# Quantising the feed-forward weights in three pieces spread over attention steps 2 to 7 of a cross-attention and FP4 feed-forward kernel

## The chip, the core and the metric

The kernel runs on one core of a Trainium2 chip. The metric is the device time of one execution in microseconds (us). A core has a matrix engine (TensorE, in the rows PE, its weight loads PEld), a vector engine (VectorE, DVE), an activation engine (ScalarE, ACT), a general engine (GpSimd, POOL) and a queue for transfers (SyncE, SP). Each runs its own list of instructions in order, and they wait for one another on semaphores.

## What is computed

The input x is 64 batches of 64 tokens of width 128. A cross-attention over a context (8 heads of 16) is added to it, then a gated feed-forward layer whose activations and weights are rounded to FP4 in blocks of 16. Cut to what matters:

```
def fp4_quant_dequant(x):                       # blocks of 16 along the last dim
    scale = max(max|xb| / 6, 1e-12)
    xn = xb / scale
    q = _GRID[searchsorted(_MID, |xn|)] * sign(xn) * scale

def fp4_linear(x, w):
    return einsum('bsk,nk->bsn', fp4_quant_dequant(x), fp4_quant_dequant(w))

x = x + xattn(ctx, layernorm(x), mask, ...)     # softmax(q k) v, then W_out
h = silu(fp4_linear(y, w_gate)) * fp4_linear(y, w_up)      # y = layernorm(x), width 128 to 352
x = x + fp4_linear(h, w_down)                   # 352 to 128
```

The three weight matrices are the same for every token, so they are quantised once.

## The kernel before

The 4096 tokens are cut into 8 groups of 512 (NG = 8, each of 4 tiles of 128 tokens). The first half of the program runs attention steps k = 0 to 8; each is a software pipeline over four stages, so that step k works on group k (normalising x, the projections of k, q and v), on group k-1 (scores, row maxima, exponentials, transposes of the probabilities, their sums), on group k-2 (attention times values, output projection) and on group k-3 (residual, second layer norm, quantisation of the activations). The second half is the feed-forward layer in 32 tiles. The order on every engine is written out by hand in an `attn_step(k)` of its own.

On PE a step begins with the mask matmuls of the scores (L984) and the scores (L992), then attention (L1018), spreading of reciprocals (L1028), the transposes of xn (L1035), the k projection (L1043), the maxima subtracted (L999), the q projection (L1049), transposes of probabilities (L1006) around the v projection (L1055), and the output projection (L1064, L1065). `v_project` waits for `qm_ok`, which is DVE's `q_masked` (L709, tile q_m), since q and v use the same PSUM bank.

On DVE a step k runs `x2_add` (L753, written to x_all), `stats2` (L679, L684), four row maxima (L717), `update` (L747), `minus_max` (L726), `block_max` (L759, tile am), `q_masked` (L709), the sums (L735) with `block_reciprocal` (L765) between them, reciprocals (L741), `stats1` of group k+2 (L679, L684), and `s3_round` (L770 and L774, tiles u and r), which rounds the activations of group k-3 and needs ACT's `y2_abs` (L532, tile a).

On POOL a step runs `rstd2_of` (L271 to L274: tiles ve, nm, rs) on the results of `stats2`, `xn2_of` (L284, tile xn), which `block_max` waits for, `xq_of`, `scales2_of`, `add_bias` (L299), `y_of` (L311), `expand_reciprocals` (L304), and `rstd1_of` (L261 to L267) on the results of `stats1`.

The weights lie in one tile w_all of 88 blocks of 16, that is 128 x 1408 values: blocks 0 to 31 are w_gate, 32 to 63 w_up, 64 to 87 w_down. Their quantisation goes through these pieces:

- DVE finds block maxima and inverse scales in step 1, POOL multiplies by them (wq_y, step 1).
- ACT takes absolute values (wq_a, L582) in step 2, in two halves of 704.
- DVE rounds in two instructions per piece: `weights_round_up` (L792) makes wq_u from wq_a and wq_y, in two halves, in step 2 ahead of `q_masked`; `weights_round_down` (L797) works on all 1408 at once at the end of step 2.
- POOL multiplies by the scales (L379), four instructions of 352 at the end of step 3, ahead of `rstd1_of(5)`.
- PE transposes gate, up and down at the ends of steps 4, 5 and 6 into the bank of the attention output (`weight_transpose`, L1074 and L1079), and ACT copies them out one step later (`weight_evac`, L537 and L539) before `attend` uses the bank again.

In step 8 and after, `gate_up(0)` needs the first two, `down` the third.

## Time and profile before

| | us |
|---|---|
| median of 3 runs | 200.22 (200.19 to 201.27) |
| the profiled execution, its own time | 199.75 |
| its span in the trace | 198.0 |
| PE busy, share of the span | 93% |
| DVE busy, share of the span | 90% |
| POOL busy, share of the span | 72% |
| ACT busy, share of the span | 67% |
| granted PE clock, all 40 slices | 0.9 or more |
| start of attention steps 2 / 8 | 24.71 / 101.73 |

The profiled execution is one of its own, and its time is the span and 1.75 us around it. Busy shares are means over stages with different limits. A row of the timeline gives the start, the time from there to the end of the group of like instructions, the engine, the line, what is written and read, the count, and in brackets how long the engine had been idle and what ended that.

### The profile page before, as it was taken

Reading aid. Unit: us, or ns where it says so; the run is one execution under the profiler, and the core shown is the slowest. Engines: PE = TensorE matmul, PEld = TensorE weight load, DVE = VectorE, ACT = ScalarE, POOL = GpSimd, SP = SyncE. Lnnn points to the kernel's source line nnn. Section 1 sums busy time; section 2 is a strip of 40 time slices with the busy share of each in tenths; the row PEclk is TensorE's granted clock in tenths of the full one; section 3 lists DMA queues with packets and bytes.
Section 4 is the critical chain, followed back from the end, with each engine's and each line's share of the span. In section 5 each row is a group of like instructions: output and inputs, shape, how many; then the busy total and the mean of one; then the engine's idle time right before and its main releaser. Section 6 shows DMA issues by size and latency. Waiting matters only on the chain.

```text
span 198.0 us, 5829 instructions
## 1 busy us (share of the span) xinstructions
PE 183.7 (93%) x2097; PEld 141.4 (71%) x2097; DVE 178.1 (90%) x391; ACT 131.9 (67%) x280; POOL 142.9 (72%) x209
## 2 busy tenths in 40 slices
PE   5989998999989999999997999689999998999884
PEld 5665775869739778597685876367777776778784
DVE  6559899999979999979979998999999989999981
ACT  3075998959777789698876945475566482665661
POOL 6360884578998795873928487797999975876791
PEclk9999999999999999999999999999999999999999
DMA  5899970400200000000000000000101010101005
GB/s 196 256 263 352 370 228 7 157 7 22 87 3 2 3 3 0 5 0 3 5 0 3 5 0 0 0 0 7 53 0 53 3 53 0 53 3 56 0 2 162
DMA packets 13699, 12.00 MB, mean 61 GB/s; under 512 B 790, under 2 KB 10590, under 8 KB 13670
## 3 DMA queue, kind: packets, MB, share of 16 engines
q1 hardware_dynamic: 13086, 11.23, 17.9%
q10 hardware_dynamic: 584, 0.39, 0.6%
q8 instruction: 17, 0.28, 0.6%
q14 instruction: 12, 0.10, 0.2%
HBM read 9.52 MB, written 2.10 MB: 59 GB/s over the span
## 4 chain that ended last, share of the span: by engine, by line
PE 47%; POOL 22%; DVE 14%; issue 12%; ACT 2%; POOLq 0%; DVEq 0%; ACTq 0%
PE bank L1055 6%; PE bank L1146 5%; POOL wq_y L395 5%; PE bank L1043 5%; POOL hq L410 3%; POOL xn L284 3%; PE bank L1114 3%; PE bank L1111 3%; PE bank L1126 3%; DVE den L735 3%; PE bank L1049 2%; PE a_pair L1006 2%; PE bank L1152 2%; PE bank L1018 2%; PE bank L992 2%
## 5 line engine op out<-in xcount | busy, mean ns | idle before, releaser
L1146 PE MATMUL bank<-wdT,hT 128*128 128x128 f32 x186 | 26.4, 278 | 1.7 <-issue 0.8
L1111 PE MATMUL bank<-guT,xqT 128*128 128x352 f32 x64 | 24.5, 464 | 1.8 <-DVE hh L865 1.8
L1146 PEld LDWEIGHTS bank<-wdT,hT 128*128 128x128 f32 x186 | 23.2, 191 | 3.1 <-issue 1.9
L1114 PE MATMUL bank<-guT,xqT 128*128 128x352 f32 x64 | 24.2, 459 | 0.0
L410 POOL TENSOR_TENSOR hq<-wq_u,sch 128x704 f32<-128x704 f32 x15 | 21.2, 1413 | 3.6 <-DVE wq_u L891 3.5
L395 POOL TENSOR_TENSOR wq_y<-hh,ivh 128x704 f32<-128x704 f32 x15 | 21.1, 1407 | 3.0 <-ACT ivh L630 2.3
L735 DVE TENSOR_REDUCE den<-prob 128x8 f32<-128x512 f32 x32 | 19.8, 664 | 0.0
L1055 PE MATMUL bank<-wsT,cT 128*128 128x128 f32 x128 | 17.0, 277 | 1.6 <-DVE q_m L709 1.6
L624 ACT COPY hT<-bank 128x384 f32<-128x384 f32 x32 | 15.2, 474 | 5.1 <-PE bank L1126 5.1
L1126 PEld LDWEIGHTS bank<-ident,hq 128*128 128x128 f32 x96 | 12.0, 141 | 7.4 <-issue 2.9
L1126 PE MATMUL bank<-ident,hq 128*128 128x128 f32 x96 | 15.9, 274 | 1.5 <-POOL hq L410 0.9
L1055 PEld LDWEIGHTS bank<-wsT,cT 128*128 128x128 f32 x128 | 15.5, 192 | 2.3 <-DVE q_m L709 2.1
L865 DVE TENSOR_TENSOR hh<-bank,mask_bc 128x352 f32<-128x352 f32 x32 | 15.9, 496 | 1.3 <-ACT mask_bc L548 0.7
L1114 PEld LDWEIGHTS bank<-guT,xqT 128*128 128x128 f32 x64 | 12.1, 190 | 6.9 <-ACT mask_bc L548 0.3
L548 ACT ACTIVATE mask_bc<-bank 128x352 f32<-128x352 f32 x32 | 14.7, 459 | 3.0 <-PE bank L1111 2.6
L508 ACT ACTIVATE k_bd<-bank,bk_of,head_of 128x512 f32<-128x512 f32 x16 | 12.4, 781 | 5.7 <-PE bank L1043 5.7
L1043 PE MATMUL bank<-cT,wsT 128*128 128x512 f32 x32 | 16.1, 620 | 0.1
L611 ACT ACTIVATE a_pair<-wq_y 128x704 f32<-128x704 f32 x15 | 11.5, 766 | 6.3 <-DVE wq_u L891 4.0
L873 DVE TENSOR_REDUCE amh<-hh 128x44 f32<-128x748 f32 x16 | 14.9, 928 | 0.4
L284 POOL TENSOR_SCALAR xn<-x_all,nm,rs 128x128 f32<-128x128 f32 x32 | 13.9, 449 | 0.8
L679 DVE BATCH_NORM_STATS2 st<-x_all 128x6 f32<-128x128 f32 x64 | 13.6, 275 | 0.7 <-DMA x_all<-in_x 0.5
L891 DVE SCALAR_TENSOR_TENSOR wq_u<-a_pair,mask_bc 128x704 f32<-128x704 f32 x15 | 13.4, 891 | 0.5
(138 smaller groups left out, 507.3 us busy)
## 6 DMA issues: line engine op xcount, KB each, us to landing
cT<-in_ctxT SPq DMA_DIRECT2D x8, 512.0 KB, 5.2
x_all<-in_x SPq DMA_DIRECT2D x8, 256.0 KB, 6.7
mask_bc<-in_mask_rows SPq DMA_DIRECT2D x8, 256.0 KB, 6.5
out_y<-mask_bc SPq DMA_DIRECT2D x7, 256.0 KB, 2.2
wsT<-in_WsT ACTq DMA_DIRECT2D x1, 256.0 KB, 4.9
out_y<-mask_bc SPq DMA_DIRECT2D x1, 192.0 KB, 2.0
w_all<-in_wg SPq DMA_DIRECT2D x1, 176.0 KB
w_all<-in_wu SPq DMA_DIRECT2D x1, 176.0 KB
```

Source lines behind the costliest of these rows:

```text
L284: last = nc.gpsimd.tensor_scalar(xn2[:, j * NB_X:(j + 1) * NB_X, :].rearrange("p n k -> p (n k)"), x_all[:, n, :], nm2[:, n:n + 1], rs2[:, ...
L395: nc.gpsimd.tensor_tensor(yh[i][:, :, :], hh[i][:, :, 0:BLK], ivh[i][:, :].unsqueeze(2).to_broadcast([P, 2 * NB_H, BLK]), ALU.mult).then_i ...
L410: nc.gpsimd.tensor_tensor(hq[i][:, :, 0:I].rearrange("p t (n k) -> p t n k", k=BLK), rh[i][:, :, :].rearrange("p (t n) k -> p t n k", t=2) ...
L624: nc.scalar.copy(hT[n % 2][:, :, :].rearrange("p c t -> p (c t)"), t_bank[place % 2][:, 0:IP]).then_inc(t_ok, 1)
L735: nc.vector.tensor_reduce(den[:, :, p, :], prob[g % 2][p][:, :, :].rearrange("r j (e s) -> r j e s", e=2), AX.X, ALU.add).then_inc(sum_ok, 1)
L865: nc.vector.tensor_tensor(hh[u % 2][:, t * NB_H:(t + 1) * NB_H, 0:BLK], gu_bank[(2 * n + 1) % 3][:, 0:I].rearrange("p (n k) -> p n k", k=BLK),
L1043: last = nc.tensor.matmul(w1[:, :], wsT[:, c, 0:D], cT[g % 4][:, c, :], start=(c == 0), stop=(c == 1))
L1055: last = nc.tensor.matmul(w0[:, j * P:(j + 1) * P], cT[g % 4][:, c, j * P:(j + 1) * P], wsT[:, c, D:2 * D], start=(c == 0), stop=(c == 1))
L1111: nc.tensor.matmul(gu_bank[2 * n % 3][:, 0:I], xqT[g % 2][:, t], guT[:, 0, :], start=True, stop=True).then_inc(pe_g, 1)
L1114: nc.tensor.matmul(gu_bank[(2 * n + 1) % 3][:, 0:I], xqT[g % 2][:, t], guT[:, 1, :], start=True, stop=True).then_inc(pe_u, 1)
L1126: last = nc.tensor.transpose(t_bank[place % 2][:, c * P:(c + 1) * P], hq[u % 2][:, n % 2, c * P:(c + 1) * P], ident[:, :])
L1146: last = nc.tensor.matmul(bank[:, j * P:(j + 1) * P], hT[n % 2][:, c, :], wdT[:, c, :], start=(c == 0), stop=(c == 2))
```

## The change

All edits are in the quantisation of the weights. The two halves and the whole become three pieces: 32 blocks (gate, 512 values), 32 blocks (up, 512) and 24 blocks (down, 384). ACT's absolute values stay in step 2, now three instructions. DVE rounds up piece 0 ahead of `q_masked` of step 2 and piece 1 at the end of step 2; it rounds down piece 0 at the end of step 3 and piece 1 at the end of step 5, each ahead of `s3_round`; it rounds piece 2 up and down at the end of step 6. POOL's product is one instruction a piece, at the very end of steps 4, 5 and 6, behind `rstd1_of`. PE's transposes move to the ends of steps 5, 6 and 7, each waiting for its own piece only, and ACT's copies to steps 6, 7 and 8.

```
-        w_halves = (slice(0, WALL // 2), slice(WALL // 2, WALL))
+        w_thirds = (slice(0, WBLK // 2), slice(WBLK // 2, WBLK), slice(WBLK, WALL))
...
+            def weights_product(c):
+                b = w_thirds[c]
+                pool.wait_ge(wr_ok, c + 1)
+                nc.gpsimd.tensor_tensor(w_all[:, b, :], wq_u[:, b, :],
+                                        wq_nsc[:, b].unsqueeze(2).to_broadcast([P, b.stop - b.start, BLK]),
+                                        ALU.mult).then_inc(wq_ok, 1)
...
-                if k == 3:
-                    pool.wait_ge(wr_ok, 1)
-                    for b in range(0, WALL, WALL // 4):
-                        w = slice(b, b + WALL // 4)
-                        nc.gpsimd.tensor_tensor(w_all[:, w, :], wq_u[:, w, :],
-                                                wq_nsc[:, w].unsqueeze(2).to_broadcast([P, WALL // 4, BLK]),
-                                                ALU.mult).then_inc(wq_ok, 1)
                 if on(g1 + 2) and k > 1:
                     rstd1_of(g1 + 2)
+                if 0 <= k - 4 < 3:
+                    weights_product(k - 4)
...
-                if 0 <= k - 5 < 3:
-                    weight_evac(k - 5)
+                if 0 <= k - 6 < 3:
+                    weight_evac(k - 6)
...
-                        for b in w_halves:
+                        for b in w_thirds:
                             nc.scalar.activation(wq_a[:, b, :], wq_y[:, b, :], ACT.Abs, scale=MAGIC).then_inc(wa_ok, 1)
...
                 if k == 2:
-                    weights_round_up()
+                    weights_round_up(0)
                 if on(g1):
                     q_masked(g1)
...
                 if k == 2:
-                    weights_round_down()
+                    weights_round_up(1)
+                if k == 3:
+                    weights_round_down(0)
+                if k == 5:
+                    weights_round_down(1)
+                if k == 6:
+                    weights_round_up(2)
+                    weights_round_down(2)
...
-                past(pe, w_sb, min(g - 2, 3))
+                past(pe, w_sb, min(g - 3, 3))
...
-                pe.wait_ge(wq_ok, 4)
-                pe.wait_ge(av_ok, c + 3)
+                pe.wait_ge(wq_ok, c + 1)
+                pe.wait_ge(av_ok, c + 4)
...
-                if 0 <= k - 4 < 3:
-                    weight_transpose(k - 4)
+                if 0 <= k - 5 < 3:
+                    weight_transpose(k - 5)
```

How the order on the engines moves, at three places. The line numbers below L300 are the same in both; further down those of the changed kernel are 7 to 10 higher in POOL's and PE's parts and 2 to 3 higher in DVE's up to its `weights_round_down`.

DVE, end of step 2 and beginning of step 3, before: the rounding up stands ahead of q_m, the rounding down ahead of x_all.

```order
L726 TENSOR_TENSOR prob<-a_pair,mx 128x512
L792 SCALAR_TENSOR_TENSOR wq_u<-wq_a,wq_y 128x704 x2
L709 SCALAR_TENSOR_TENSOR q_m<-bank,b_kvq,mask_bc 128x512
L735 TENSOR_REDUCE den<-prob 128x4x2 x4
L741 RECIPROCAL rden<-den 128x32
L679 BN_STATS st<-x_all 128x6 x4
L684 BN_AGGR mv<-st 128x2 x4
L797 SCALAR_TENSOR_TENSOR wq_u<-wq_a,wq_u 128x1408
L753 TENSOR_TENSOR x_all<-bank,x_all 128x512
```

The same place of DVE with the change.

```order
L728 TENSOR_TENSOR prob<-a_pair,mx 128x512
L794 SCALAR_TENSOR_TENSOR wq_u<-wq_a,wq_y 128x512
L711 SCALAR_TENSOR_TENSOR q_m<-bank,b_kvq,mask_bc 128x512
L737 TENSOR_REDUCE den<-prob 128x4x2 x4
L743 RECIPROCAL rden<-den 128x32
L681 BN_STATS st<-x_all 128x6 x4
L686 BN_AGGR mv<-st 128x2 x4
L794 SCALAR_TENSOR_TENSOR wq_u<-wq_a,wq_y 128x512
L755 TENSOR_TENSOR x_all<-bank,x_all 128x512
```

One piece of 512 is now ahead of q_m and one ahead of x_all, where 1408 values each were.

DVE, end of step 6, with the change: before, L741 was followed by L770 at once.

```order
L743 RECIPROCAL rden<-den 128x32
L794 SCALAR_TENSOR_TENSOR wq_u<-wq_a,wq_y 128x384
L800 SCALAR_TENSOR_TENSOR wq_u<-wq_a,wq_u 128x384
L772 SCALAR_TENSOR_TENSOR u<-a,y 128x512
L776 SCALAR_TENSOR_TENSOR r<-a,u 128x512
L755 TENSOR_TENSOR x_all<-bank,x_all 128x512
```

Both roundings of the third piece stand ahead of the rounding of the activations.

POOL, end of step 3 and beginning of step 4, before.

```order
L304 COPY rden_bc<-rden 128x512
L379 TENSOR_TENSOR w_all<-wq_u,wq_nsc 128x352 x4
L261 TENSOR_SCALAR ve<-mv 128x4
L262 TENSOR_SCALAR nm<-mv 128x4
L264 TENSOR_TENSOR rs<-ve,minus_half 128x4
L267 TENSOR_TENSOR nb<-nm,rs 128x4
L271 TENSOR_SCALAR ve<-mv 128x4
```

POOL, end of step 4 and beginning of step 5, with the change (the end of step 5 reads alike).

```order
L311 COPY rden_bc<-rden 128x512
L261 TENSOR_SCALAR ve<-mv 128x4
L262 TENSOR_SCALAR nm<-mv 128x4
L264 TENSOR_TENSOR rs<-ve,minus_half 128x4
L267 TENSOR_TENSOR nb<-nm,rs 128x4
L298 TENSOR_TENSOR w_all<-wq_u,wq_nsc 128x512
L271 TENSOR_SCALAR ve<-mv 128x4
L272 TENSOR_SCALAR nm<-mv 128x4
L274 TENSOR_TENSOR rs<-ve,minus_half 128x4
L284 TENSOR_SCALAR xn<-x_all,nm,rs 128x128 x4
```

The product now stands between the last instruction of `rstd1_of` and the first of `rstd2_of`; nothing stands there in step 3 any more, and in step 6, where no `rstd1_of` is left, the product (128x384) follows rden_bc at once.

## Rows read from the trace of the kernel before

**Rows 1.** The page, part 1: busy us, share of the span, instructions of each engine

```profile
PE 183.7 (93%) x2097; PEld 141.4 (71%) x2097; DVE 178.1 (90%) x391; ACT 131.9 (67%) x280; POOL 142.9 (72%) x209
```

**Rows 2.** Timeline of PE: start, length, ...; first mask matmul of steps 2, 3, 4, 5, 7, 8

```profile
24.71 0.39 PE L984 MATMUL bank<-neg_mask,sel 2*128 2x512 bf16 x2 [0.37 <-ACT probT L527]
...
38.00 0.39 PE L984 MATMUL bank<-neg_mask,sel 2*128 2x512 bf16 x2
...
50.19 0.39 PE L984 MATMUL bank<-neg_mask,sel 2*128 2x512 bf16 x2
...
64.54 0.39 PE L984 MATMUL bank<-neg_mask,sel 2*128 2x512 bf16 x2
...
89.54 0.39 PE L984 MATMUL bank<-neg_mask,sel 2*128 2x512 bf16 x2
...
101.73 0.39 PE L984 MATMUL bank<-neg_mask,sel 2*128 2x512 bf16 x2
```

**Rows 3.** Timeline of PE inside steps 2, 3 and 4

```profile
33.36 1.16 PE L1055 MATMUL bank<-wsT,cT 128*128 128x128 f32 x8 [0.60 <-DVE q_m L709]
...
44.66 1.14 PE L1006 MATMUL bank<-ident,prob 128*128 128x128 f32 x8
...
45.64 1.06 PE L1055 MATMUL bank<-wsT,cT 128*128 128x128 f32 x8
...
53.05 0.30 PE L1018 MATMUL bank<-probT,val 128*32 128x64 f32 x4 [0.31 <-issue]
...
57.45 1.14 PE L1006 MATMUL bank<-ident,prob 128*128 128x128 f32 x8
...
59.59 1.16 PE L1055 MATMUL bank<-wsT,cT 128*128 128x128 f32 x8 [1.00 <-DVE q_m L709]
```

**Rows 4.** Timeline of DVE, steps 2 to 8

```profile
29.88 2.76 DVE L792 SCALAR_TENSOR_TENSOR wq_u<-wq_a,wq_y 128x704 f32<-128x704 f32 x2
...
38.63 0.68 DVE L753 TENSOR_TENSOR x_all<-bank,x_all 128x512 f32<-128x512 f32 x1
...
50.41 1.16 DVE L774 SCALAR_TENSOR_TENSOR r<-a,u 128x512 f32<-128x512 f32 x1
...
51.49 0.68 DVE L753 TENSOR_TENSOR x_all<-bank,x_all 128x512 f32<-128x512 f32 x1
...
58.19 0.69 DVE L759 TENSOR_REDUCE am<-xn 128x32 f32<-128x512 f32 x1 [1.14 <-POOL xn L284]
...
65.04 0.68 DVE L753 TENSOR_TENSOR x_all<-bank,x_all 128x512 f32<-128x512 f32 x1
...
71.17 0.75 DVE L709 SCALAR_TENSOR_TENSOR q_m<-bank,b_kvq,mask_bc 128x512 f32<-128x512 f32 x1
...
88.68 0.69 DVE L770 SCALAR_TENSOR_TENSOR u<-a,y 128x512 f32<-128x512 f32 x1 [1.30 <-ACT a L532]
...
102.53 0.68 DVE L753 TENSOR_TENSOR x_all<-bank,x_all 128x512 f32<-128x512 f32 x1
```

**Rows 5.** Timeline of POOL, steps 2 to 5

```profile
29.96 1.93 POOL L299 TENSOR_TENSOR x_all<-x_all,b_out 128x512 f32<-128x512 f32 x1
...
49.04 3.92 POOL L379 TENSOR_TENSOR w_all<-wq_u,wq_nsc 128x352 f32<-128x352 f32 x4
...
61.33 1.06 POOL L311 TENSOR_TENSOR y<-xn,iv 128x512 f32<-128x512 f32 x1
...
63.73 0.72 POOL L261 TENSOR_SCALAR ve<-mv 128x4 f32<-128x4 f32 x1 [0.55 <-DVE mv L684]
...
64.53 0.64 POOL L262 TENSOR_SCALAR nm<-mv 128x4 f32<-128x4 f32 x1
...
66.24 0.20 POOL L267 TENSOR_TENSOR nb<-nm,rs 128x4 f32<-128x4 f32 x1
...
67.13 0.20 POOL L271 TENSOR_SCALAR ve<-mv 128x4 f32<-128x4 f32 x1 [0.69 <-DVE mv L684]
```

**Rows 6.** Timeline of ACT, step 2: absolute values of the weights

```profile
28.82 1.47 ACT L582 ACTIVATE wq_a<-wq_y 128x704 f32<-128x704 f32 x2
```

More of the change, by code:

```diff
@@ L786, in weights_scales, with weights_round_up, weights_round_down @@
                 nc.vector.reciprocal(wq_iv[:, :], wq_up[:, :]).then_inc(wiv_ok, 1)
-            def weights_round_up():
+            def weights_round_up(c):
+                b = w_thirds[c]
                 dve.wait_ge(wy_ok, 1)
-                for i, b in enumerate(w_halves):
-                    dve.wait_ge(wa_ok, i + 1)
-                    nc.vector.scalar_tensor_tensor(out=wq_u[:, b, :], in0=wq_a[:, b, :], scalar=FLOOR * MAGIC,
-                                                   in1=wq_y[:, b, :], op0=ALU.max, op1=ALU.add).then_inc(wu_ok, 1)
-            def weights_round_down():
-                dve.wait_ge(wu_ok, 2)
-                nc.vector.scalar_tensor_tensor(out=wq_u[:, :, :], in0=wq_a[:, :, :], scalar=FLOOR * MAGIC,
-                                               in1=wq_u[:, :, :], op0=ALU.max, op1=ALU.subtract).then_inc(wr_ok, 1)
+                dve.wait_ge(wa_ok, c + 1)
+                nc.vector.scalar_tensor_tensor(out=wq_u[:, b, :], in0=wq_a[:, b, :], scalar=FLOOR * MAGIC,
+                                               in1=wq_y[:, b, :], op0=ALU.max, op1=ALU.add).then_inc(wu_ok, 1)
+            def weights_round_down(c):
+                b = w_thirds[c]
+                dve.wait_ge(wu_ok, c + 1)
+                nc.vector.scalar_tensor_tensor(out=wq_u[:, b, :], in0=wq_a[:, b, :], scalar=FLOOR * MAGIC,
+                                               in1=wq_u[:, b, :], op0=ALU.max, op1=ALU.subtract).then_inc(wr_ok, 1)
             dve.wait_ge(c_id, 3)
```

## The prediction, made before the changed kernel was run

> **What bounds the kernel now.** The page's first part says that PE is busy 93% of the span and DVE 90% [rows 1], so neither has much room. What the change touches lies in the attention steps, so the view to read next is PE's timeline, and in it the starts of the steps [rows 2]. Step 3 takes 50.19 - 38.00 = 12.19 us and step 7 101.73 - 89.54 = 12.19. Steps 5 and 6 together take 89.54 - 64.54 = 25.00, 12.50 each: with the weight transposes at their end a step is 0.31 longer. Two steps stand out: step 2 with 13.29 and step 4 with 14.35.
>
> PE's timeline inside the steps says why [rows 3]. In an undisturbed step the v projection (L1055) starts 45.64 - 38.00 = 7.64 us after the masks. In step 2 it starts at 33.36, or 8.65 after, with 0.60 idle until q_m. In step 4 it starts at 59.59, or 9.40 after, with 1.00 idle until q_m. Part of that 1.76 is something else: L1006 starts 57.45 - 50.19 = 7.26 after the masks where step 3 has 44.66 - 38.00 = 6.66, and these 0.60 us come from a break among the L1018 matmuls that no engine explains ("issue", at 53.05). The wait for q_m is then 1.16.
>
> DVE's timeline says why q_m is late [rows 4]. In step 2 the rounding up takes 2.76 us right in front of it. In step 4 DVE stood still 1.14 us ahead of am, waiting for POOL's xn; and POOL's timeline shows the four products, 49.04 to 52.96, with `rstd1_of` and `rstd2_of` queued behind them [rows 5].
>
> The same view holds a warning. I measure DVE from one x_all to the next: 38.63 to 51.49 is 12.86, of which 0.47 is a u/r pair stretched (r took 1.16 where a like instruction takes 0.69); 51.49 to 65.04 less the 1.14 idle is 12.41. So DVE's own work in a step is 12.4 us, as much as PE's 12.19 to 12.50. A rounding instruction put into a step is not free.
>
> **The change, part by part.** I write X for the start of x_all (DVE) and M for the masks (PE). From the rows: am starts about X + 5.5 (71.17 less the 0.69 of am, less 65.04); q_m ends at X + 6.88; the next X comes 65.04 - 58.19 = 6.85 after am; q_m must be done by M + 7.6, or PE waits.
>
> *Step 2, absolute values.* Two instructions of 704 take 1.47 [rows 6]; three pieces have the same elements and one more start. The cost lies between nothing and half that pair, 0.73; as the elements stay the same I take 0.1. It is on the path, because the k copy and the exponentials follow on ACT.
>
> *Step 2, rounding up.* One piece of 512 (0.69, the price of u, which has this form and size [rows 4]) is done by 30.6, and q_m then waits for PE's projection, not the reverse. The step's surplus over 12.19 was 1.10. PE's idle time and the slower first pair behind it (1.16 against 1.06) make at least 0.70 of it, and 33.36 - 24.71 - 7.64 + 0.10 = 1.11 is the most. L1006 depends on ACT too, whose absolute values stay, so I take 0.85. Net 0.75: step 3 begins at 37.25. The second piece at the end of step 2 (0.65) fits, as DVE is about 1 us earlier there.
>
> *Step 3.* X moves from 0.63 behind M to level with it. q_m waits for PE's projection (about M + 6.6 = 43.85); from q_m to the next X is 6.85 - 0.6 = 6.25, and the rounding down adds 0.65: X = 50.75. PE takes its 12.19: M of step 4 is 49.45. DVE is 1.3 behind, as before.
>
> *Step 4.* No products ahead of xn: am at 56.25, q_m done at 57.65, and PE, with its 0.60 break (I keep it: the instructions up to there are the same), wants it at 57.7. The wait of 1.16 is gone, and 0.31 of transposes with it: from L1055 to the next M was 64.54 - 59.59 = 4.95, now 4.65. M of step 5 is 62.35, 2.2 earlier than before; X is 56.25 + 6.85 = 63.1.
>
> *Step 4, product of piece 0 on POOL.* It takes 1.06, the price of y, 512 values as well. It stands behind `rstd1_of(6)`. That sequence took from 63.73 to 66.44, 2.71 us, since its first two small instructions took 0.72 and 0.64 where 0.20 is usual: they started just after u and r did [rows 5]. The same meets it again at 61.75: done 64.45, product done 65.5. `rstd2_of` could have started 67.13 - 65.04 = 2.1 after X, at 65.2. So it is 0.3 late, and xn, am and q_m with it, as am starts as soon as xn is there.
>
> *Step 5.* q_m done at 63.1 + 6.9 + 0.3 = 70.3 against 70.0 on PE: wait 0.3, and 0.1 for the slower first pair. M of step 6 is 62.35 + 12.5 + 0.4 = 75.25. X is 63.1 + 0.3 + 12.35 + 0.65 (rounding down of piece 1) = 76.4.
>
> *Step 6.* q_m done at 83.3, PE wants it at 82.85: wait 0.45 and 0.1. M of step 7 is 75.25 + 12.5 + 0.55 = 88.3. Product 1 on POOL ends near 78.4, when `rstd2_of` may start at 78.5; I count nothing, at most 0.5. The two roundings of piece 2 (between 0.35 and 0.69 each, about 0.55 by size) go into the 1.30 that DVE stood idle here for ACT's a [rows 4], and fill it. But the product of piece 2 becomes ready as u and r come up. Here the rows show what happens when both engines read two operands from SBUF: in step 2 DVE's 2.76 and POOL's L299 (1.93, where y of the same size takes 1.06 [rows 5]) stretched each other, and r took 0.47 more beside the products. The collision costs between 0.47 and a whole product, 0.78 by size from the 1.06; I take 0.65. X is then about 89.4.
>
> The Trainium skill, "SBUF — State Buffer", section "Who interferes with whom", says that a VectorE instruction with two SBUF inputs and a GpSimd instruction that reads SBUF exclude each other for the whole instruction, whichever starts first. The rows of step 2 agree. By that rule r would wait out the whole product, and the result would be 0.1 to 0.2 later than with the 0.65 that I take.
>
> *Step 7.* q_m done at 96.3, PE wants it at 95.9: wait 0.4 and 0.1. L1055 starts near 96.4, before it was 89.54 + 7.64 = 97.2: 0.8 earlier. The transposes now at the end of this step cost PE 0.31, but in step 8 DVE's x_all stands at 102.53, 0.80 behind the masks at 101.73, so DVE leads there and they are covered; were they not, 0.31 is lost.
>
> *Sum.* Gained: 0.75 in step 2 and 1.2 in step 4. Given back: 0.4 in step 5, 0.55 in step 6, 0.5 in step 7. Net 0.5; the running figures say 0.8, since the 0.31 of transposes that leaves step 4 comes back where it is covered. I take 0.6. Nothing in the feed-forward half is edited, and all of it follows step 8. Own time of the execution 199.75 - 0.6 = 199.15; the median of the runs shown is 200.22, 0.47 above that execution, so 199.6.
>
> **The rivals.**
> 1. *Forecast, chance 0.50:* both stalls go, DVE and POOL give back two thirds. Gain 0.1 to 1.1, so 199.1 to 200.1.
> 2. *DVE's load alone comes back, chance 0.25:* `rstd1_of` slips through between u and r, so product 0 is done before `rstd2_of` may start, and product 2 misses r. Saved: 0.3 in step 5 and 0.65 in step 7. Gain 0.6 + 0.3 + 0.3 (half of the last is slack) = 1.2: 199.0. For it: DVE's order is fixed, POOL's only 0.3 late. Against: ve met u in step 4.
> 3. *All of it is gained, chance 0.08:* 0.75 + 1.2 and no new wait, 198.2; with 1.1 in step 2, 197.9. Against: DVE's 12.4 a step.
> 4. *Slower, chance 0.12:* products 0 and 1 push xn of steps 5 and 6 by their whole 1.06 each, since `rstd1_of` is held up by the added rounding too. Beyond the forecast that is 0.75 and 1.06: net 0.6 - 1.8 = -1.2, 201.4. It decides once POOL's nb of step 5 ends less than 1.06 ahead of DVE's second layer norm of group 3. Against: the three held instructions would need 3.5 us, not 2.7.
> 5. *No effect at all, chance 0.05:* the break at 53.05 or another one grows by what is won; 200.2.
>
> **How the numbers follow.** A measurement can tell about 1% (2.0 us) from no change. Faster than 198.2 is only the outer part of case 3 and a sliver of case 2: 0.07. Slower than 202.2 takes case 4 with another 0.8: 0.04. The rest, 0.89, is within 1%. The range of 8 in 10 goes from 198.4 to 200.9: it holds case 1, 2 and 5 and the near halves of 3 and 4, and the bounds of the unknown costs (0.73 for the absolute values, 0.5 for product 1).
>
> **What would show it.** Right: L1055 has no idle time for q_m in steps 2 to 4, and step 4 falls to about 12.9; steps 5, 6 and 7 grow to about 12.9 to 13.1, with L1055 waiting for q_m in each; am in step 5 waits for xn; in step 6 u or r takes over 1.1. Wrong: steps 5 to 7 keep 12.5, or POOL's ve after a product starts as soon as mv is there; a k copy of step 2 later by more than 0.2; a break in PE's stream of over 0.6 at another place.

## The result and the profile of the changed kernel

| | before | changed |
|---|---|---|
| median, us | 200.26 (16 runs, 199.79 to 201.27 and one of 1029.09) | 199.42 (16 runs, 198.84 to 200.52) |
| the profiled execution, its own time | 199.75 | 199.67 |
| its span | 198.0 | 197.9 |
| ratio of the times, 95% interval | | 0.9957, 0.9941 to 0.9972 |

The changed kernel is 0.4% faster, which is 0.86 us (0.56 to 1.18 from the interval). That is within 1%. The forecast was 199.6 us, and a saving of 0.6. Slow executions, such as the one of 1029.09 us and others over 1.5% above the fastest, are in none of the ratios, and of the one profiled execution among them (201.96 us, the run with all roundings in step 2) only step lengths are used, at a granted clock of 1.00. Part 1 of the changed kernel's page, against [rows 1], hardly moves, since the work is nearly the same and only its place is another:

```profile
PE 183.7 (93%) x2097; PEld 141.2 (71%) x2097; DVE 177.3 (90%) x394; ACT 132.2 (67%) x281; POOL 142.0 (72%) x208
```

The changed kernel's timeline of PE (start, length, engine, line, tiles, shapes, count, idle time and releaser) shows more. It has the first mask matmul of steps 2 to 8, as [rows 2] had of before, and between them the v projection L1065 (L1055 before), a break in step 4 and the last transposes:

```profile
25.51 0.39 PE L994 MATMUL bank<-neg_mask,sel 2*128 2x512 bf16 x2 [0.37 <-ACT probT L529]
...
33.39 1.06 PE L1065 MATMUL bank<-wsT,cT 128*128 128x128 f32 x8
...
37.93 0.39 PE L994 MATMUL bank<-neg_mask,sel 2*128 2x512 bf16 x2
...
50.12 0.39 PE L994 MATMUL bank<-neg_mask,sel 2*128 2x512 bf16 x2
...
53.43 0.30 PE L1028 MATMUL bank<-probT,val 128*32 128x64 f32 x4 [0.76 <-issue]
...
58.82 1.06 PE L1065 MATMUL bank<-wsT,cT 128*128 128x128 f32 x8
...
63.36 0.39 PE L994 MATMUL bank<-neg_mask,sel 2*128 2x512 bf16 x2
...
71.05 1.16 PE L1065 MATMUL bank<-wsT,cT 128*128 128x128 f32 x8
...
76.00 0.39 PE L994 MATMUL bank<-neg_mask,sel 2*128 2x512 bf16 x2
...
83.82 1.16 PE L1065 MATMUL bank<-wsT,cT 128*128 128x128 f32 x8
...
88.77 0.39 PE L994 MATMUL bank<-neg_mask,sel 2*128 2x512 bf16 x2
...
96.65 1.16 PE L1065 MATMUL bank<-wsT,cT 128*128 128x128 f32 x8
...
101.20 0.49 PE L1089 MATMUL bank<-ident,w_all 128*128 128x128 f32 x3
...
101.62 0.39 PE L994 MATMUL bank<-neg_mask,sel 2*128 2x512 bf16 x2
```

L1065 no longer waits for q_m in steps 2 and 4 (it did in [rows 3], 0.60 and 1.00), and its first pair there takes 1.06 again. In steps 5, 6 and 7 it now starts 7.69, 7.82 and 7.88 after the masks, where 7.64 is the undisturbed distance, and its first pair takes 1.16. The reader sees two full stalls replaced by three small ones.

The same on DVE, against [rows 4]. The timeline of the changed kernel's DVE in start-up and in steps 2 to 8:

```profile
11.46 0.88 DVE L681 BATCH_NORM_STATS2 st<-x_all 128x6 f32<-128x128 f32 x4 [2.08 <-DMA x_all<-in_x]
...
32.38 0.75 DVE L711 SCALAR_TENSOR_TENSOR q_m<-bank,b_kvq,mask_bc 128x512 f32<-128x512 f32 x1 [1.03 <-PE bank L1059]
...
38.04 0.69 DVE L755 TENSOR_TENSOR x_all<-bank,x_all 128x512 f32<-128x512 f32 x1 [0.43 <-PE bank L1075]
...
62.82 0.69 DVE L772 SCALAR_TENSOR_TENSOR u<-a,y 128x512 f32<-128x512 f32 x1 [0.17 <-ACT a L534]
...
69.67 0.67 DVE L761 TENSOR_REDUCE am<-xn 128x32 f32<-128x512 f32 x1
...
75.02 0.66 DVE L800 SCALAR_TENSOR_TENSOR wq_u<-wq_a,wq_u 128x512 f32<-128x512 f32 x1
75.59 0.68 DVE L772 SCALAR_TENSOR_TENSOR u<-a,y 128x512 f32<-128x512 f32 x1
...
86.64 0.49 DVE L794 SCALAR_TENSOR_TENSOR wq_u<-wq_a,wq_y 128x384 f32<-128x384 f32 x1
87.17 0.84 DVE L800 SCALAR_TENSOR_TENSOR wq_u<-wq_a,wq_u 128x384 f32<-128x384 f32 x1
87.94 0.68 DVE L772 SCALAR_TENSOR_TENSOR u<-a,y 128x512 f32<-128x512 f32 x1
88.65 1.21 DVE L776 SCALAR_TENSOR_TENSOR r<-a,u 128x512 f32<-128x512 f32 x1
89.79 0.68 DVE L755 TENSOR_TENSOR x_all<-bank,x_all 128x512 f32<-128x512 f32 x1
...
102.09 0.68 DVE L755 TENSOR_TENSOR x_all<-bank,x_all 128x512 f32<-128x512 f32 x1
```

In step 2 q_m waits for PE's projection by 1.03, so DVE leads. Am of step 5 (69.67) waits for nothing. At the end of step 6 two instructions are longer than their like: L800 with 0.84 and r with 1.21. And POOL, to be set beside [rows 5]:

```profile
62.75 0.20 POOL L261 TENSOR_SCALAR ve<-mv 128x4 f32<-128x4 f32 x1 [0.55 <-DVE mv L686]
63.03 0.54 POOL L262 TENSOR_SCALAR nm<-mv 128x4 f32<-128x4 f32 x1
...
64.79 1.06 POOL L298 TENSOR_TENSOR w_all<-wq_u,wq_nsc 128x512 f32<-128x512 f32 x1
66.27 0.20 POOL L271 TENSOR_SCALAR ve<-mv 128x4 f32<-128x4 f32 x1 [0.42 <-DVE mv L686]
...
86.79 0.81 POOL L311 COPY rden_bc<-rden 128x512 f32<-128x512 f32 x1 [0.21 <-DVE rden L743]
88.10 1.22 POOL L298 TENSOR_TENSOR w_all<-wq_u,wq_nsc 128x384 f32<-128x384 f32 x1 [0.49 <-DVE wq_u L800]
```

The product of piece 0 is done 0.42 before `rstd2_of` of step 5 can start. It is not in the way.

The absolute values, ACT's timeline, against [rows 6]:

```profile
29.61 1.56 ACT L584 ACTIVATE wq_a<-wq_y 128x512 f32<-128x512 f32 x3
```

Worked out from the starts of the masks and of x_all in each trace:

| step | 2 | 3 | 4 | 5 | 6 | 7 | x_all of step 8 after masks of step 2 |
|---|---|---|---|---|---|---|---|
| before | 13.29 | 12.19 | 14.35 | 12.49 | 12.51 | 12.19 | 77.82 |
| changed | 12.42 | 12.19 | 13.24 | 12.64 | 12.77 | 12.85 | 76.58 |

The last column is the one that counts, since everything behind it follows step 8: 1.24 us less. The traces bear this out: in all fourteen, of the kernel before, the changed one and the experiments below, DVE's last instruction (L904 before) starts 92.97 to 93.17 us after x_all of step 8. The profiled execution of the changed kernel hardly shows the 1.24 in its own time. Its steps begin at 25.51 instead of 24.71, since DVE waited 2.08 us in start-up for a transfer of x. And from DVE's last instruction to the end of the span, a stretch in which the last transfer of the output is under way, it took 2.76 us instead of 2.48. Over the fourteen traces this last stretch scatters between 2.4 and 4.4 us.

### The profile page after: what moved, and what is told of

The parts are those of the page before. It is cut to its first block, busy times and chain, and to the rows that moved or that the text cites. A ratio compares the mean times of both kernels' runs of the same rounds, so it can differ in the third digit from the quotient of the medians.

```text
span 197.9 us, 5833 instructions
## 1 busy us (share of the span) xinstructions
PE 183.7 (93%) x2097; PEld 141.2 (71%) x2097; DVE 177.3 (90%) x394; ACT 132.2 (67%) x281; POOL 142.0 (72%) x208
## 4 chain that ended last, share of the span: by engine, by line
PE 55%; POOL 17%; issue 11%; DVE 7%; DMA 4%; ACT 2%; SPq 1%; POOLq 0%; DVEq 0%; ACTq 0%
PE bank L1065 7%; PE bank L1156 5%; PE bank L1053 5%; POOL wq_y L397 5%; DMA x_all<-in_x 4%; POOL hq L412 3%; PE bank L1028 3%; PE bank L1124 3%; PE bank L1121 3%; PE bank L1016 3%; PE a_pair L1016 3%; PE bank L1136 3%; PE bank L1002 3%; PE bank L1059 3%; POOL xn L284 2%
## 5 line engine op out<-in xcount | busy, mean ns | idle before, releaser
L1065 PE MATMUL bank<-wsT,cT 128*128 128x128 f32 x128 | 17.2, 278 | 0.1
L1065 PEld LDWEIGHTS bank<-wsT,cT 128*128 128x128 f32 x128 | 15.5, 192 | 0.9 <-DVE q_m L711 0.6
```

The source lines that it names most:

```text
L1065: last = nc.tensor.matmul(w0[:, j * P:(j + 1) * P], cT[g % 4][:, c, j * P:(j + 1) * P], wsT[:, c, D:2 * D], start=(c == 0), stop=(c == 1))
```

## The experiments

Two theories were set against each other. **DVE's load**: a step of DVE is as long as one of PE, so that a stall of PE taken away comes back as soon as DVE carries the roundings elsewhere. **POOL's place**: what counts is only which small POOL instructions stand behind a product, or run into DVE's u and r. A third cause came up with the traces, the break in PE's stream. Step lengths and the last column are worked out as above. The size of a break is worked out from the first transposes of probabilities (L1006 before): in step 4 it is what they start later than 6.66 us after the masks, the distance in step 3. In step 2, where this distance holds ACT's absolute values too, it is the idle time of PE at its place. The median of the kernel before was 200.39, 200.55 and 200.59 us beside the three groups of runs, so compare the ratios to it and not the times.

### Half of the rounding up moved within step 2, products left as they were

On the kernel before:

```
-                for i, b in enumerate(w_halves):
+                for i, b in ((half, w_halves[half]),):
...
                 if k == 2:
-                    weights_round_up()
+                    weights_round_up(0)
...
                 if k == 2:
+                    weights_round_up(1)
                     weights_round_down()
```

> The kernel before, with only the second half of the rounding up moved from ahead of q_masked to the end of step 2. Theory 1 (DVE is as full as PE, so a rounding moved within its order turns up again): step 2 falls from 13.29 to about 12.45 us, but x_all of step 3 starts about 1.35 behind the masks and step 3 grows from 12.19 to about 12.95; step 4 keeps its stall behind POOL's products; time 0 to 0.2 below before. Rival (only what stands right ahead of q_m counts): step 3 keeps 12.19, time 0.85 below before.

Measured: 200.31 us, ratio 1.0001 (0.9976 to 1.0026). Step 2 is 12.88 with a break of 0.53 in it, step 3 is 12.97 instead of 12.19. PE's timeline of this kernel:

```profile
30.12 0.59 PE L1044 MATMUL bank<-cT,wsT 128*128 128x512 f32 x1 [0.53 <-issue]
...
45.91 1.16 PE L1056 MATMUL bank<-wsT,cT 128*128 128x128 f32 x8 [0.52 <-DVE q_m L709]
```

The wait for q_m left step 2 and turned up in step 3, because the roundings that now stand at the end of step 2, 0.86 and 1.63 us, pushed x_all to 1.45 behind the masks. X_all of step 8 comes 78.23 after the masks of step 2, 0.41 later than before, about as much as the break in step 2 made PE late there (its L1006 starts 7.35 after the masks, before it was 6.90). So moving this rounding within its step gained nothing. That speaks for DVE's load, where it exceeds what a step has free.

### All roundings in step 2, the products and transposes as in the change

```
                 if k == 2:
-                    weights_round_up(0)
+                    for c in range(3):
+                        weights_round_up(c)
...
                 if k == 2:
-                    weights_round_up(1)
-                if k == 3:
-                    weights_round_down(0)
-                if k == 5:
-                    weights_round_down(1)
-                if k == 6:
-                    weights_round_up(2)
-                    weights_round_down(2)
+                    for c in range(3):
+                        weights_round_down(c)
```

> The changed kernel with all DVE roundings back in step 2 (three pieces up ahead of q_masked, three down at its end); POOL's products and PE's transposes stay where the change puts them. Theory 1 (what steps 5 to 7 lose comes from DVE's roundings there): step 2 back to 13.3, step 4 stays near 12.8 to 13.3, steps 5, 6 and 7 each fall to 12.5; time within 0.3 of the changed kernel, and 0.6 to 0.9 below before. Rival (they lose to POOL's products and PE's later transposes): steps 5 to 7 keep 12.64, 12.77 and 12.85, time about 0.9 above the changed kernel, that is no gain over before.

Measured: 200.07 us, 0.9973 (0.9948 to 0.9998). Steps 2 to 7: 13.35 (with a break of 0.90), 12.29, 13.23, 12.65, 12.67, 12.51. The wait of step 4 goes without any spreading of DVE's roundings: step 4 is as short as in the changed kernel. And x_all of step 8 comes 77.17 after the masks of step 2. So 77.82 - 77.17 = 0.65 us of the 1.24 are POOL's and PE's part of the change, and the other 0.59 come from spreading DVE's roundings. That is a sum of two effects: step 2 stays long (13.35), while steps 5 to 7 without roundings take 37.83, against 38.26 in the changed kernel. Of step 2 the break alone would explain the length: its L1055 starts 8.71 after the masks with no idle time for q_m. But q_m, behind three roundings up of 2.82 us, ends only there (34.30), so without the break it would hold PE until 8.66. Steps 5 and 6 did not fall to the 12.5 that was expected; 0.15 of each stays without DVE's roundings.

### The product of piece 2 held until r is done

```
                 pool.wait_ge(wr_ok, c + 1)
+                if c == 2:
+                    pool.wait_ge(r2_ok, 4)
```

> The changed kernel, POOL's product of piece 2 also waiting for r of step 6 (r2_ok). Theory 1 (product and r shut each other out): r of step 6 falls from 1.21 to 0.70, x_all follows about 0.5 earlier, step 7 falls from 12.85 to about 12.5, time 0.35 to 0.5 below the changed kernel. Rival (r is long for another reason, or DVE's lateness is hidden): step 7 keeps 12.8, time as the changed kernel.

Measured: 199.63 us, 0.9958 (0.9925 to 0.9990). Step 7 is 12.51 instead of 12.85. This kernel's DVE, first in step 5 and then at the end of step 6:

```profile
69.77 0.69 DVE L763 TENSOR_REDUCE am<-xn 128x32 f32<-128x512 f32 x1 [0.27 <-POOL xn L284]
...
87.29 0.84 DVE L802 SCALAR_TENSOR_TENSOR wq_u<-wq_a,wq_u 128x384 f32<-128x384 f32 x1
88.05 0.68 DVE L774 SCALAR_TENSOR_TENSOR u<-a,y 128x512 f32<-128x512 f32 x1
88.77 0.69 DVE L778 SCALAR_TENSOR_TENSOR r<-a,u 128x512 f32<-128x512 f32 x1
```

r is back at 0.69: its 1.21 in the changed kernel was the product. L802 keeps its 0.84, so that stretch is not the product's; it stands beside POOL's spreading of the reciprocals. But step 5 became 13.00 and step 4 12.67, though nothing was edited there. Here the break in step 4 was 0.36, in the changed kernel's trace 1.05. With the short break POOL shows what the prediction had described:

```profile
62.61 0.72 POOL L261 TENSOR_SCALAR ve<-mv 128x4 f32<-128x4 f32 x1 [0.55 <-DVE mv L688]
63.42 0.64 POOL L262 TENSOR_SCALAR nm<-mv 128x4 f32<-128x4 f32 x1
...
65.28 1.06 POOL L300 TENSOR_TENSOR w_all<-wq_u,wq_nsc 128x512 f32<-128x512 f32 x1
66.42 0.20 POOL L271 TENSOR_SCALAR ve<-mv 128x4 f32<-128x4 f32 x1
...
89.61 0.84 POOL L300 TENSOR_TENSOR w_all<-wq_u,wq_nsc 128x384 f32<-128x384 f32 x1 [1.89 <-DVE r L778]
```

ve and nm meet u and r, take 0.72 and 0.64, and `rstd2_of` follows the product without a gap. The last line is the held product of piece 2: beside x_all, which reads PSUM and takes its usual 0.69, it takes 0.84.

The expected 0.35 to 0.5 us did not come. The ratio is that of the changed kernel, and x_all of step 8 comes 76.56 after the masks of step 2, against 76.58. Step 7 won 0.34 and steps 4 and 5 together 0.21, but step 2 took 12.96 instead of 12.42, with a second break in it (0.62 idle).

### The products ahead of the powers

```
-                if on(g1 + 2) and k > 1:
-                    rstd1_of(g1 + 2)
                 if 0 <= k - 4 < 3:
                     weights_product(k - 4)
+                if on(g1 + 2) and k > 1:
+                    rstd1_of(g1 + 2)
```

> The changed kernel with each of POOL's products ahead of rstd1_of instead of behind it. Theory 1 (products collide with u and r of the same step): product 0 delays u of step 4 and product 1, which waits for the rounding down of step 5, delays u or r there by 0.5 to 1.0; steps 5 and 6 grow from 12.64 and 12.77 to about 13.0 and 13.4; time 0.7 to 1.2 above the changed kernel. Rival (the order on POOL is indifferent, since POOL stood idle 0.42 after each product): steps 5 and 6 as they are, time within 0.2.

Measured: 200.77 us, 1.0010 (0.9985 to 1.0034). Steps 5, 6, 7 are 12.88, 13.48, 12.86, and x_all of step 8 comes 77.64 after the masks of step 2. In the medians the whole gain is gone. This kernel's POOL, DVE and PE around the product of piece 1:

```profile
75.69 1.44 POOL L298 TENSOR_TENSOR w_all<-wq_u,wq_nsc 128x512 f32<-128x512 f32 x1 [1.12 <-DVE wq_u L800]
```

```profile
76.25 1.43 DVE L776 SCALAR_TENSOR_TENSOR r<-a,u 128x512 f32<-128x512 f32 x1
```

```profile
84.47 1.16 PE L1065 MATMUL bank<-wsT,cT 128*128 128x128 f32 x8 [0.73 <-DVE q_m L711]
```

The price here isn't xn being late, since am waits for nothing in that step. It is that POOL's product becomes ready just as u and r run: r takes 1.43, x_all starts 1.66 behind the masks, and q_m is 0.73 late. Behind the powers the product misses r in steps 4 and 5. The order is worth 39.22 - 38.26 = 0.96 us in steps 5 to 7, 77.64 - 76.58 = 1.06 us up to x_all of step 8, and 1.1 us in the medians' ratios.

### No roundings at all

The roundings are left out, and the product reads wq_a instead.

```
-                pool.wait_ge(wr_ok, c + 1)
-                nc.gpsimd.tensor_tensor(w_all[:, b, :], wq_u[:, b, :],
+                pool.wait_ge(wa_ok, c + 1)
+                nc.gpsimd.tensor_tensor(w_all[:, b, :], wq_a[:, b, :],
...
-                if k == 2:
-                    weights_round_up(0)
...
-                if k == 3:
-                    weights_round_down(0)
-                if k == 5:
-                    weights_round_down(1)
-                if k == 6:
-                    weights_round_up(2)
-                    weights_round_down(2)
```

> The changed kernel without any of DVE's six rounding instructions of the weights: the weights go on as scaled absolute values, so the output is not the reference's. POOL's products and PE's transposes stay in their places. Theory 1 (DVE's roundings and the one collision are what steps 5 to 7 lose): steps 5, 6 and 7 take 12.5 each instead of 12.64, 12.77 and 12.85, step 2 stays at 12.4; time 0.7 to 1.0 below the changed kernel. The product of piece 2 is free to run right behind rden_bc and may still touch u or r. Rival (PE's later transposes and POOL's products cost it): steps 5 to 7 stay, time within 0.2 of the changed kernel.

Measured: 199.48 us, 0.9939 (0.9906 to 0.9972). Steps 5 to 7: 12.65, 12.69, 12.51, in sum 0.41 less than in the changed kernel. The x_all of step 5 still starts 0.83 behind the masks, as in the changed kernel, although DVE had nothing extra to do. So step 5's added 0.15 is not the roundings' doing: PE lost 0.31 of transposes at the end of step 4, and what comes before x_all didn't move up with it. Of the 0.31 less work of PE, 0.15 was lost again.

In step 6 am waits 0.28 for POOL's xn: the meeting of ve and u (0.72, 0.64) now stands ahead of the product of piece 1. Step 6 is 0.18 longer than before the change, where with the rounding it was 0.26 longer, so the meeting costs most of what taking out the rounding gave.

Steps 5 and 6 did not fall to 12.5 each, as was expected, and the ratio shows 0.4 us less than the changed kernel's, not 0.7 to 1.0. X_all of step 8 comes 75.92 after the masks of step 2, 0.66 less than in the changed kernel. Of that 0.41 are steps 5 to 7 and 0.27 a smaller break in step 4 (0.78).

### The roundings down of pieces 0 and 1 earlier

```
                     weights_round_up(1)
-                if k == 3:
                     weights_round_down(0)
-                if k == 5:
+                if k == 3:
                     weights_round_down(1)
```

> The changed kernel with the rounding down of piece 0 moved to the end of step 2 and that of piece 1 to the end of step 3; none is left in step 5. Theory 1 (a rounding costs where DVE has no idle time, and is free in step 2, where DVE stood idle 1.03 and 0.43): step 3 stays at 12.19, step 5 near 12.6, step 6 falls from 12.77 to 12.5, step 7 stays near 12.8 through the collision of product 2; time 0.2 to 0.4 below the changed kernel. Rival: the extra rounding in step 2 puts x_all of step 3 behind and the loss only moves forward, step 3 or 4 grow by 0.3; time as the changed kernel.

Measured: 199.61 us, 0.9922 (0.9890 to 0.9955). Step 3 keeps 12.18 although step 2 now carries two roundings ahead of x_all, since the second one went into the 0.43 that x_all waited for PE; x_all still starts 0.10 behind the masks. Step 6 is 12.69 against 12.77. It would be 12.5, but this kernel's DVE and POOL show the same meeting as above, ahead of the product of piece 1 (73.98). Ahead of that of piece 0 (61.53) it isn't there, though the break in step 4 was only 0.63:

```profile
81.13 0.69 DVE L761 TENSOR_REDUCE am<-xn 128x32 f32<-128x512 f32 x1 [0.28 <-POOL xn L284]
```

```profile
61.53 0.20 POOL L261 TENSOR_SCALAR ve<-mv 128x4 f32<-128x4 f32 x1 [0.55 <-DVE mv L686]
...
73.98 0.73 POOL L261 TENSOR_SCALAR ve<-mv 128x4 f32<-128x4 f32 x1 [0.56 <-DVE mv L686]
74.78 0.64 POOL L262 TENSOR_SCALAR nm<-mv 128x4 f32<-128x4 f32 x1
```

The ratio is lower than the changed kernel's, but the edit can't be given all of that. X_all of step 8 comes 76.09 after the masks of step 2, 0.49 less than in the changed kernel, and 0.42 of this is the smaller break in step 4; the rest is step 6.

### A transfer of the context moved out of the break

In the changed kernel 512 KB of context are issued at 47.99. Nearly all of their packets pass from 49 to 51 us, just ahead of the matmuls in which the break of step 4 stands (51.58 to 53.43). The last transfer is held back by one step, so that it no longer runs there.

```
-                past(sp, pe_v, g - 3)
+                past(sp, pe_v, g - 3 if g < NG - 1 else g - 2)
```

> The changed kernel with the last transfer of the context (issued at 47.99 in step 3) held back by one step. Theory 1 (the break of 1.05 us among the matmuls of L1028 in step 4 is PE's next piece of code, 16 KB, coming in behind that transfer): the break falls under 0.3, step 4 from 13.24 to about 12.6, POOL's product 0 then runs into xn of step 5, which gives back 0.2 to 0.3; time 0.1 to 0.5 below the changed kernel. Rival (the break belongs to the place in the program, whatever the transfers do): 0.6 to 1.05 stays, time as the changed kernel.

Measured: 199.71 us, 0.9951 (0.9918 to 0.9984). The break falls to 0.35 and step 4 to 12.68, but step 5 rises to 12.99, with ve at 0.73 and nm at 0.64: the picture of the run with the held product once more. 12.68 + 12.99 = 25.67, against 13.24 + 12.64 = 25.88 in the changed kernel. Of 0.70 less break 0.21 arrives. X_all of step 8 comes 76.37 after the masks of step 2, and the ratio is that of the changed kernel.

The DMA view of the stretch from 50 to 51 us, first of the changed kernel (queue, kind: packets, MB, share of the engines):

```profile
q1 hardware_dynamic: 147, 0.27, 70.2%
q8 instruction: 1, 0.02, 5.5%
```

The same stretch with the transfer moved:

```profile
q8 instruction: 1, 0.02, 5.8%
```

In both a packet of instructions lands there (q8), in the first beside the context (q1), in the second alone. But the run with the held product has both in the same stretch too (q1 at 92.1%, q8 at 6.0%), and its break was 0.36. So the transfer beside the instructions doesn't by itself make the long break.

### The repairs together, twice, and the changed kernel again

The earlier roundings, the held product of piece 2, and the products of pieces 0 and 1 put between `y_of` and `expand_reciprocals`, where DVE runs its sums:

```
                     y_of(g4)
+                if 0 <= k - 4 < 2:
+                    weights_product(k - 4)
...
-                if 0 <= k - 4 < 3:
-                    weights_product(k - 4)
+                if k == 6:
+                    weights_product(2)
```

> The changed kernel with three repairs: roundings down one step earlier, the product of piece 2 behind r of step 6, products 0 and 1 ahead of rden_bc in steps 4 and 5 (between y and rden_bc, where POOL waits anyway). Theory 1: no step but 4 (the break) is above its 12.19 or 12.5; steps 5, 6, 7 take 12.5, x_all keeps 0.5 behind the masks; time 0.6 to 0.9 below the changed kernel, ratio to before about 0.992. Rival (the remaining waits are elsewhere): 0.3 below or less.

Measured: 198.95 us, 0.9927 (0.9896 to 0.9958). Steps 5 to 7: 12.65, 12.49, 12.51.

With the moved transfer as well:

> The changed kernel with the three repairs (roundings down one step earlier, product 2 behind r, products 0 and 1 ahead of rden_bc) and the last context transfer a step later. If that transfer makes the break in step 4 larger, the break stays at or below 0.4 (0.35 was seen with it moved, 0.35 to 1.18 with it in place) and step 4 takes 12.5 to 12.7, time 0.2 to 0.5 below the three repairs alone. Rival (the break's size has another cause): it lies anywhere between 0.35 and 1.2, and the time is that of the three repairs.

Measured: 198.81 us, 0.9899 (0.9842 to 0.9955). The break in step 4 is 0.32 and step 4 is 12.66, step 5 12.68: here a shorter break is no longer given back.

The changed kernel and the repaired one again, side by side:

> The changed kernel once more, beside the repaired ones on one chip: ratio to before 0.994 to 0.997, steps 2 and 3 at 12.4 and 12.19, step 7 at 12.85. Step 5 depends on the break in step 4: if that is under 0.5, am waits for xn and step 5 takes about 13.0; if it is near 1.0, step 5 takes about 12.65.

> The three repairs once more: steps 6 and 7 at 12.5, no idle time of am for xn in step 5 whatever the break is; 0.5 to 0.9 below the changed kernel of this call, ratio to before 0.991 to 0.994.

Measured: changed 200.08 us, 0.9952 (0.9913 to 0.9992); repaired 199.75 us, 0.9937 (0.9900 to 0.9975). The repaired kernel's DVE at the end of step 6, and its POOL in step 4:

```profile
86.68 0.69 DVE L776 SCALAR_TENSOR_TENSOR u<-a,y 128x512 f32<-128x512 f32 x1
87.40 0.69 DVE L780 SCALAR_TENSOR_TENSOR r<-a,u 128x512 f32<-128x512 f32 x1
```

```profile
60.02 1.07 POOL L300 TENSOR_TENSOR w_all<-wq_u,wq_nsc 128x512 f32<-128x512 f32 x1
...
65.30 0.20 POOL L271 TENSOR_SCALAR ve<-mv 128x4 f32<-128x4 f32 x1 [1.44 <-DVE mv L690]
```

r takes 0.69, and `rstd2_of` has 1.44 us to spare where it had 0.42. In the traces x_all of step 8 comes 76.11 and 75.78 after the masks of step 2, against 76.58 and 76.95 in the changed kernel: 0.8 less in the mean. Steps 5 to 7 give 0.6 of this (37.65 and 37.65, against 38.26 and 38.27), and 0.2 is the break of step 4 (0.90 in both, against 1.05 and 1.14). In the medians the difference is 0.3 and 0.15% of the time, and the intervals overlap. That the repair shortens steps 5 to 7 is shown, and DVE's last instruction still follows x_all of step 8 by 93.0 us. In the times it isn't resolved, as start-up and the last stretch scatter by more: the latter took 2.37 and 3.82 us in the repaired kernel's traces, 2.76 and 2.47 in the changed kernel's.

### The kernel before once more

> The kernel before, profiled once more, for two things that differ between single executions. The start-up: both traces of its code at hand have the masks of step 2 at 24.71, those of the changed code between 24.72 and 25.85. If this is chance of the first transfers, the start lies anywhere between 24.7 and 25.9; if it hangs on the program, it is 24.71 again, and the changed kernel then loses about 0.5 us there. The break in PE's stream: 0.60 or less at the same place of step 4 if it is larger in the changed kernel only, up to 1.2 if it varies by itself. The lengths of steps 5 to 7 should be 12.49, 12.51 and 12.19 whatever the theory.

Measured: 199.78 us. This is a single execution. The masks of step 2 stand at 24.72, the break is 0.59, and the lengths of the steps are the same as before to 0.01.

## Why the prediction was right or wrong

The total held: 0.6 was forecast and 0.86 measured, inside the forecast case. That it came so near is partly luck, as the terms of the sum didn't all hold. Gained were 0.87 in step 2 and 1.16 + 0.1 in step 4, and 0.31 of transposes went where they are covered; given back were 0.76 instead of 1.45. That makes 1.68. A longer break took 0.45 of it, which leaves the 1.24 up to x_all of step 8 (within rounding), twice the forecast. In the medians less than that was measured; a longer start-up, which the prediction didn't have, may be the rest.

- **Step 2, right.** 0.75 forecast, 13.29 - 12.42 = 0.87 found. The absolute values cost 1.56 - 1.47 = 0.09; 0.1 was taken.
- **Step 4, right in mechanism, its length off.** The wait of 1.16, with the slower pair behind it and 0.31 of transposes, is gone: 14.35 - 1.16 - 0.1 - 0.31 = 12.78. It became 13.24, as the break that the prediction kept at 0.60 was 1.05.
- **Step 5, the step that failed.** "So it is 0.3 late, and xn, am and q_m with it" isn't what the changed kernel's trace shows. The longer break held PE and ACT back, u waited 0.17 for ACT's a, ve got ahead of it (0.20), and the product was 0.42 early. In the two traces with a break of 0.36 and 0.35 the forecast picture is there: ve 0.72, am 0.27 and 0.28 behind xn, step 5 at 13.00. So the mechanism exists, but only with a short break. With a break of 0.63, near the 0.60 that the prediction kept, the run with the earlier roundings has u waiting 0.17 for a, ve at 0.20 and step 5 at 12.65. So the forecast picture would most likely not have come at the forecast break either. One of the prediction's own signs of being wrong appeared here: ve behind the product starts as soon as mv is there (66.27). The prediction treated the break and the meeting as two independent terms; they trade against each other.
- **Steps 5 and 6, sized too high.** X (x_all) behind M (masks) may grow to 0.8 before PE waits, since q_m ends 6.8 after X. Of the 0.50 that it was before, 0.3 is free, and the prediction counted this but carried the 0.3 of step 5 forward and took 0.65 for a rounding down that costs 0.57. q_m was 0.05 and 0.18 late, where 0.3 and 0.45 were forecast. With 0.1 for each slower pair the steps give back 0.15 and 0.26, not 0.4 and 0.55.
- **Step 7, right in kind, smaller in size.** The collision of product and r cost r 0.52 (1.21 against 0.69 with the product held), not 0.65. The product alone takes 0.84 (0.80 by size from 1.06; the prediction had 0.78). q_m was 0.24 late instead of 0.4; with the pair that is 0.35 of the 0.66 by which step 7 is longer. The other 0.31 are the transposes, and they were covered as forecast: x_all of step 8 is still 0.47 behind the masks (102.09 - 101.62), where it was 0.80.
- **Roundings of piece 2.** That they "fill" the 1.30 idle time of DVE was right: u starts at 87.94, 0.83 before the masks; with no roundings at all it starts at 87.04 in that run's trace, 0.84 before them. This holds even with L800 stretched from 0.49 to 0.84, which the prediction didn't have.

The 0.76 given back are 0.15 + 0.26 + 0.35. One reading of the prediction was loose: it set POOL's L299 in step 2 (1.93) against y (1.06); its own like takes 1.28 in step 3. Rival 2 (DVE's load alone) had its first half right, the product of piece 0 in time, and its second half wrong, since product 2 did meet r. Rival 4 (slower) is excluded by am, which never waited for a whole product; that case was not far off all the same, as the run with the products ahead of the powers lost the whole gain with one instruction order, though through r and not through xn.

Of the two theories set against each other neither is enough alone. DVE's load shows where the roundings alone were moved (step 3 after half of the rounding up, step 2 with all of them). POOL's place shows where only POOL's products were moved (r in step 6 with the product held, r in step 5 with the products ahead of the powers).

On the collision in step 6, the rows say: the product of piece 2 was issued at 88.10, while u ran until 88.62, and ended at 89.32; r ended at 89.86. Counted from u's end the product took 0.70, and r took 0.54 behind it. The Trainium skill, "SBUF — State Buffer", section "Who interferes with whom", has it that either engine waits out the whole instruction of the other. The rows agree but for a small part: alone the product takes 0.84 and r 0.69, so 0.14 and 0.15 of them still ran beside the other instruction. In the run with the products ahead of the powers it is the same: the product, 1.06 alone, ends 0.92 after u, and r ends 0.55 after the product. That is why r came only 0.52 late, less than the 0.65 that the sum had, where the prediction had put the outcome by this rule 0.1 to 0.2 above it.

Two things stay open. The first is the break: it was 0.60 and 0.59 in two traces of the kernel before and 0.50 in the first experiment; with the changed code and the transfer kept it was 0.64 to 1.18 in eight traces and 0.36 in one, and in the two with the transfer moved 0.35 and 0.32. That it comes from instructions fetched beside the transfer was only argued, and the 0.36 with the transfer in place speaks against it. In six traces, the first experiment's among them, a second break of 0.35 to 0.90 stood in step 2.

The second is the start-up: three traces of the code before have the masks of step 2 at 24.71 or 24.72, eleven of the changed code lie between 24.71 and 25.85, 25.16 in the mean. Both programs are the same up to there but for the place of later code. DVE's wait for the first x differs too: 0.21 to 0.64 us in the three, 0.98 to 2.42 in the eleven, and the masks of step 2 are late by what exceeds about 1.3. If it hangs on the program, 1.24 less about 0.45 is 0.8 us, near the 0.86 measured; it wasn't tried apart. Against it stands that the traced executions of the kernel before (199.75 and 199.78) are near its fastest, 0.5 below its median, so the others lost time somewhere too. Between the fastest executions the difference is larger: 199.79 against 198.84 is 0.95, and beside the second run of the changed kernel 199.76 against 198.69 is 1.07.

## What to carry to other kernels

Where two engines are equally full, removing a stall brings its length only as far as the second engine has room for the work that caused it. Look for the holes of the engine that receives the work (here 1.30 ahead of u in step 6, and in step 2, once a part of the work has left it, 1.03 ahead of q_m), and put the work there first. In this kernel a POOL product belongs beside DVE work that reads PSUM (0.84 beside x_all) or reduces (1.07 beside the sums, as long as alone), not beside u and r, which read two tiles in SBUF, the core's own buffer; its place in the order was worth nearly as much (1.06 us up to x_all of step 8) as the whole change (1.24). And an irregular break of PE is a term of the sum: it can hide a collision that appears when the break is short. Where start-up and end scatter as here, compare two traces between fixed instructions behind the start-up and not by their spans.

## What the runs showed that was not expected

- Less break isn't less time. With 0.70 us taken from the break, steps 4 and 5 together became only 0.21 shorter, since the collision behind it came back.
- A POOL copy that spreads 32 values to 512 (rden_bc) also meets DVE's rounding: it took 0.81 where 0.61 is usual, and L800 took 0.84 where 0.49 is the price of that size.
- Small POOL instructions on 128x4 values take 0.20 to 0.72 depending on whether DVE's u has started; a delay of 0.17 us in u decides which.
- Start-up differs by up to 1.14 us (24.71 to 25.85 for the masks of step 2) between traces of the changed code and its variants; in the profiled one of the changed kernel it was DVE waiting for a transfer of x (2.08 us).
